# Axial stage of a four-layer image kernel: unit sums taken by ScalarE and put in place by GpSimd; ends of the first attention altered

### What is the reference?

```python
def _L0_conv_ref(x, W1, W3, W5, Wdw, Wproj, temperature):      # 8 heads of 32 channels, 4096 pixels
    ...
    q, k = (l2n(q), l2n(k))
    attn = jnp.einsum('bhnc,bhmc->bhnm', q, k) * temperature
    attn = jax.nn.softmax(attn, axis=-1)
    o = jnp.einsum('bhnm,bhmc->bhnc', attn, v)
    ...
def _L3_conv_ref(x, mask_h, mask_w, Wq, bq, Wk, bk, Wv, bv, Wlepe, blepe, Wo, bo):   # 8 heads of 32
    ...
    attn_w = jax.nn.softmax(jnp.einsum('bhqnd,bhknd->bhnqk', qr, kr) + mask_w[None, None], axis=-1)
    v1 = jnp.einsum('bhnqk,bhknd->bhqnd', attn_w, vr)
    attn_h = jax.nn.softmax(jnp.einsum('bqwnd,bkwnd->bwnqk', qr, kr) + mask_h[None, None], axis=-1)
    out = jnp.einsum('bwnqk,bkwnd->bqwnd', attn_h, v1)
    out = out.reshape(B, H, W, C) + lepe
    return out @ Wo.T + bo
```

### What does the change do?

In the axial stage ScalarE copies a unit's sums out of PSUM with one plain move into a buffer set aside; GpSimd then copies them into V (passes 0 and 1) or adds them to L (passes 2 and 3), two operations a unit, and its three earlier transposing copies are put between these. The last unit stays with VectorE. All items' probabilities are moved by VectorE, and in every pass four of the eight moves of turned values are ScalarE's. The buffer of masked scores has two places instead of three. In the first attention the first columns of the stacks are loaded ahead of the rest, the exponentials' function is called once early, and the scores and exponentials made ahead past the last group, with the load for them, are left out. The output weights are allotted after the linear step instead of ahead of it (not shown). The output weights are allotted after the linear step instead of ahead of it (not shown).

```diff
...
-                def load(head, s):
+                def load_columns(head, s, q_columns, k_columns, sem):
                     at = head * HD
                     for i, (a, b) in enumerate(((0, 0), (0, 1), (1, 0), (1, 1))):
                         part = slice(i * HD, (i + 1) * HD)
-                        sp.dma_start(qs[part, s, :], parts_dram[0, a, ds(at, HD), :]).then_inc(loaded[s], 16)
-                        sp.dma_start(ks[part, s, :], parts_dram[1, b, ds(at, HD), :]).then_inc(loaded[s], 16)
+                        sp.dma_start(qs[part, s, q_columns], parts_dram[0, a, ds(at, HD), q_columns]).then_inc(sem, 16)
+                        sp.dma_start(ks[part, s, k_columns], parts_dram[1, b, ds(at, HD), k_columns]).then_inc(sem, 16)
+
+                def load_v(head, s):
                     sp.dma_start(vs[s][:, :, :].rearrange("p m c -> p (m c)"),
                                  vt_dram[ds(head, 1), :, :].rearrange("h p n -> (h p) n")).then_inc(v_loaded[s], 16)
...
-                load(0, 0)
+                def load(head, s):
+                    load_columns(head, s, slice(0, PX), slice(0, PX), loaded[s])
+                    load_v(head, s)
+
+                load_columns(0, 0, slice(0, Q_FIRST), slice(0, K_FIRST), begun)
+                load_columns(0, 0, slice(Q_FIRST, PX), slice(K_FIRST, PX), loaded[0])
+                load_v(0, 0)
                 load(1, 1)
...
-                    if s == 0:
-
-                        load(0, 0)
-                sp.wait_ge(loaded[0], 16 * LOADS * (HEADS // 2 + 1))
-                sp.wait_ge(v_loaded[0], 16 * (HEADS // 2 + 1))
...
-                def tiles(g, s, nb, s_next, nb_next, next_loaded=None):
...
                     for mt in range(MT):
-                        ahead = mt + LAG
+                        ahead = min(mt + LAG, MT) if last else mt + LAG
                         if ahead == MT and next_loaded is not None:
                             pe.wait_ge(loaded[s_next], next_loaded)
-                        pe.wait_ge(exped, g * MT + (ahead - 1))
+                        pe.wait_ge(exped, g * MT + (max(ahead - 1, mt + 1)))
                         if ahead < MT:
                             scores(s, nb, ahead)
-                        else:
+                        elif not last:
                             scores(s_next, nb_next, ahead - MT)
...
-                pe.wait_ge(loaded[0], 16 * LOADS)
+                pe.wait_ge(begun, 16 * LOADS)
                 for mt in range(LAG):
                     if mt >= 2:
                         pe.wait_ge(exped, mt - 1)
                     scores(0, 0, mt)
+                pe.wait_ge(loaded[0], 16 * LOADS)
...
@@ -975,8 +983,14 @@
                                 pe.wait_ge(v_loaded[s], hp * 16 + 16)
                             if nb < NNB - 1:
                                 tiles(g, s, nb, s, nb + 1)
+                            elif last and s == 1:
+                                tiles(g, s, nb, s, nb, last=True)
                             else:
                                 tiles(g, s, nb, 1 - s, 0, (hp + (1 + s)) * (16 * LOADS))
+
+                with pe.Fori(0, HEADS // 2 - 1) as hp:
+                    pair(hp, False)
+                pair(HEADS // 2 - 1, True)
...
                 act.wait_ge(tstep, 5)
+                act.activation(spare[:, 2:3], shift[:, 0:1], ACT.Exp)
...
-
-                for mt in range(LAG - 2):
-                    act.wait_ge(scored, NG * MT + mt + 1)
-                    act.wait_ge(summed, NG * MT + mt + 1 - R)
-                    act.wait_ge(added, NG * FOURS * ADDS + adds_until(mt) - R // FOUR * ADDS)
-                    exp(NG, 0, mt)
...
-        s = n.sb("s", [P, R, CH])
+        s = n.sb("s", [P, 2, CH])
+        aside = n.sb("lines_aside", [P, 2, 2, CH])
...
+        COPY_AFTER = (UNITS - 1, UNITS, 2 * UNITS - 1)
...
                 use_of_v[p + 1, GROUP_AT.index(i % NI)] = len(by)
-                by.append("act" if p + 1 == NP - 1 else "dve")
+                by.append("act" if i % 2 == 1 else "dve")
             use_of_item[i] = len(by)
-            by.append("act" if passes[p][1] == 1 and i % 2 == 1 else "dve")
+            by.append("dve")
...
-                for k, (dst, src) in enumerate(COPIES):
+                def copy(k):
+                    dst, src = COPIES[k]
                     pool.wait_ge(scored, NI if k < 2 else 2 * NI)
                     if k:
                         pool.wait_ge(permuted, UNITS * k)
@@ -2086,6 +2099,22 @@
                         pool.tensor_copy(turned_lines(dst)[:, u * UNIT:(u + 1) * UNIT, :],
                                          padded(src, SIDE).rearrange("p y x -> p x y")[:, u * UNIT:(u + 1) * UNIT, :]
                                          ).then_inc(permuted, 1)
+
+                for unit in range(NP * UNITS - 1):
+                    p, u = divmod(unit, UNITS)
+                    b, d = passes[p]
+                    pool.wait_ge(taken, unit + 1)
+                    for par in range(2):
+                        own = slice(u * UNIT + par, (u + 1) * UNIT, 2)
+                        got = aside[:, unit % 2, par, :]
+                        if d == 0:
+                            dst = V_[:, b, :].rearrange("p (x y) -> p y x", y=SIDE)[:, own, :]
+                            pool.tensor_copy(dst, got.rearrange("p (y x) -> p y x", x=SIDE)).then_inc(line, 1)
+                        else:
+                            dst = L[:, b, :].rearrange("p (y x) -> p x y", x=SIDE)[:, own, :]
+                            pool.tensor_tensor(dst, got.rearrange("p (x y) -> p x y", y=SIDE), dst, ALU.add).then_inc(line, 1)
+                    if unit in COPY_AFTER:
+                        copy(COPY_AFTER.index(unit))
             @block.tensor
             def _(pe):
@@ -2133,9 +2162,7 @@
                         for g in range(GROUPS - 2, GROUPS):
                             wait_moved(pe, use_of_v[p, g])
                     if j == 0 and unit >= 2:
-                        pe.wait_ge(line, 2 * min(unit - 1, CB * UNITS))
-                        if unit - 1 > CB * UNITS:
-                            pe.wait_ge(added, 2 * (unit - 1 - CB * UNITS))
+                        pe.wait_ge(taken, unit - 1)
...
-                        ins = act.activation(e[:, i % R, at], s[:, i % R, at], ACT.Exp, bias=mx[:, i % R, g:g + 1],
+                        ins = act.activation(e[:, i % R, at], s[:, i % 2, at], ACT.Exp, bias=mx[:, i % R, g:g + 1],
...
-                def lines(i):
-
-                    p, u, j = items[i]
-                    b, d = passes[p]
-                    act.wait_ge(product, i + 1)
-                    for par in range(2):
-                        dst = V_[:, b, :].rearrange("p (x y) -> p y x", y=SIDE)[:, u * UNIT + par:(u + 1) * UNIT:2, :]
-                        act.activation(dst, ps_v[:, (p * UNITS + u) % 2, par, :].rearrange("p (y x) -> p y x", x=SIDE),
-                                       ACT.Identity).then_inc(line, 1)
+                def take(unit):
+
+                    act.wait_ge(product, HPB * (unit + 1))
+                    if unit >= 2:
+                        act.wait_ge(line, 2 * (unit - 1))
+                    act.activation(aside[:, unit % 2, :, :], ps_v[:, unit % 2, :, :], ACT.Identity).then_inc(taken, 1)
...
                     exp(i)
-                    if i:
-                        if group_at(i - 1):
-                            move_v(*group_at(i - 1))
-                        move(i - 1)
-                    if i >= 2 and items[i - 1][2] == 0 and passes[items[i - 2][0]][1] == 0:
-                        lines(i - 2)
-                move(N - 1)
+                    if i and group_at(i - 1):
+                        move_v(*group_at(i - 1))
+                    if i >= 2 and items[i - 1][2] == 0:
+                        take((i - 1) // HPB - 1)
...
-                    if i >= R:
-                        dve.wait_ge(exped, i - R + 1)
+                    if i >= 2:
+                        dve.wait_ge(exped, i - 1)
...
-                    if by[use] == "dve":
-                        dve.wait_ge(turned, use + 1)
-                        if i >= 2:
-                            dve.wait_ge(product, i - 1)
-                        dve.tensor_copy(pt[:, i % 2, :], ps_t[:, use % 2, :]).then_inc(moved["dve"], 1)
+                    dve.wait_ge(turned, use + 1)
+                    if i >= 2:
+                        dve.wait_ge(product, i - 1)
+                    dve.tensor_copy(pt[:, i % 2, :], ps_t[:, use % 2, :]).then_inc(moved["dve"], 1)
...
+                    dve.wait_ge(line, 2 * (i // HPB))
...
-                    if i >= 2 and items[i - 1][2] == 0 and passes[items[i - 2][0]][1] == 1:
-                        add_lines(i - 2)
...
```

More of the change, by code:

```diff
@@ L815 @@
 SCORE_RANGE = 60.0
+Q_FIRST = PARTS * QC
+K_FIRST = 8 * P
 MT = PX // P
@@ L852, in attention @@
         loaded = [n.sem(f"stack_loaded{i}") for i in range(2)]
+        begun = n.sem("first_columns_loaded")
```

(28 more changed lines are left out.)

### What does the profiler show before the change?

One profiled execution on the slowest core, in us unless ns is written; L12 is line 12 of the kernel. 1 busy time (PEld: TensorE's weight loads), 2 busy tenths in 40 slices (PEclk: granted clock), 3 DMA queues, 4 the chain that ended last, 5 costly groups with the idle time before them and its releaser, 6 DMA issues. The chain is left out here.

```text
span 2730.0 us, 63987 instructions
## 1 busy us (share of the span) xinstructions
PE 2477.3 (91%) x26266; PEld 1398.2 (51%) x26266; DVE 2096.8 (77%) x2529; ACT 1598.1 (59%) x2495; POOL 301.8 (11%) x317
## 2 busy tenths in 40 slices
PE   6999999599999999999999978757898889989887
PEld 2444444355555554555566644423444465657774
DVE  7999999688988888888889864349999931028884
ACT  3011111199999999999999930325555531127882
POOL 0000000000000000000000000037677600002100
PEclk9999999799999999999999988777999999988898
DMA  5132330330101010110101021279999930010003
GB/s 190 52 136 107 119 114 31 101 106 5 46 5 46 5 45 15 36 35 16 46 5 46 7 81 55 60 245 409 406 406 401 375 129 18 23 32 3 3 3 124
DMA packets 93182, 278.69 MB, mean 102 GB/s; under 512 B 12816, under 2 KB 36640, under 8 KB 88752
## 3 DMA queue, kind: packets, MB, share of 16 engines
q0 software_dynamic: 41760, 151.55, 14.1%
q1 hardware_dynamic: 37656, 102.12, 12.4%
q10 hardware_dynamic: 13504, 21.11, 2.2%
HBM read 232.11 MB, written 38.42 MB: 99 GB/s over the span
## 5 line engine op out<-in xcount | busy, mean ns | idle before, releaser
L988 ACT ACTIVATE att_exp<-att_scores,att_affine_now 128x1368 f32<-128x1368 f32 x771 | 1035.0, 1402 | 13.1 <-PE att_scores L919 12.4
L919 PE MATMUL att_scores<-att_q_stack,att_k_stack 128*32 128x456 f16 x9276 | 820.3, 359 | 26.2 <-DMA att_k_stack<-unit_parts 17.1
L953 PE MATMUL att_pv<-att_exp,att_v_stack 128*32 128x456 f32 x4608 | 774.1, 548 | 0.2 <-issue 0.2
L1050 DVE TENSOR_TENSOR att_exp_sum<-att_exp_sum,att_exp 128x1368 f32<-128x1368 f32 x384 | 607.9, 1583 | 19.8 <-ACT att_exp L988 2.1
L919 PEld LDWEIGHTS att_scores<-att_q_stack,att_k_stack 128*32 128x32 f16 x9276 | 347.7, 96 | 396.7 <-ACT att_exp L988 211.2
L933 PE MATMUL att_pv<-att_exp_sum,att_pick 128*32 128x456 f32 x1158 | 539.6, 548 | 0.0
L402 PE MATMUL conv_pm<-conv_points,conv_w_points 128*128 128x504 f32 (+2 forms) x928 | 396.4, 587 | 0.7 <-ACT conv_stage L492 0.7
L1046 DVE TENSOR_TENSOR att_exp_sum<-att_exp 128x1368 f32<-128x1368 f32 x192 | 304.0, 1583 | 113.2 <-ACT att_exp L988 113.2
L1654 POOL DMA_INDIRECT dcn_gathered<-corner_table,corners_index x288 | 270.8, 940 | 160.5 <-issue 64.6
L402 PEld LDWEIGHTS conv_pm<-conv_points,conv_w_points 128*128 128x128 f32 x928 | 174.7, 190 | 222.4 <-issue 220.8
L1709 DVE SCALAR_TENSOR_TENSOR dcn_ps_v<-dcn_gathered,corners_weight,dcn_ps_v 128x256 f32<-128x256 f32 x576 | 238.7, 483 | 33.6 <-ACT dcn_ps_v L1666 33.3
(11 more groups left out here) (247 smaller groups left out, 2502.5 us busy)
## 6 DMA issues: line engine op xcount, KB each, us to landing
conv_w_even<-in_w_v SPq DMA_DIRECT2D x12, 960.0 KB, 4.8
att_q_stack<-unit_parts SPq DMA_DIRECT2D x36, 256.0 KB, 5.9
att_k_stack<-unit_parts SPq DMA_DIRECT2D x36, 256.0 KB, 6.7
unit_parts<-conv_stage ACTq DMA_DIRECT2D x8, 1024.0 KB, 4.0
corner_table<-off_x_turned SPq DMA_DIRECT2D x32, 256.0 KB, 4.0
conv_w_odd<-in_w_v SPq DMA_DIRECT2D x12, 640.0 KB, 5.9
conv_w_even<-in_w_k SPq DMA_DIRECT2D x12, 384.0 KB, 3.0
att_v_stack<-v_turned SPq DMA_DIRECT2D x9, 512.0 KB, 9.5
```

Of the source, the lines that this page charges most:

```text
L919: mm = pe.matmul(sc[k:k + HD, mt % 2, c, 0:QC], ks[:, s, mt * P + k:mt * P + k + HD], qs[:, s, BEGIN[nb] + c * QC:BEGIN[nb] + (c + 1) * QC ...
L953: mm = pe.matmul(pv[c * HD:(c + 1) * HD, slot, 0:QC], vs[s][:, mt, :], e[:, mt % R, c, :], start=mt == 0, stop=mt == MT - 1)
L988: act.activation(e[:, mt % R, :, :], sc[:, mt % 2, :, 0:QC], ACT.Exp, scale=rate, bias=cur[:, slot, 1:2]).then_inc(exped, 1)
L1050: dve.tensor_tensor(t, t, e[:, at + k, :, :], ALU.add).then_inc(added, 1)
```

### How long did it take before?

| | before |
|---|---|
| median of three runs | 2725.36 us |
| profiled execution, own time / span | 2731.78 us / 2730.0 us |
| granted TensorE clock, mean over the span | 0.943 |
| busy over the span: PE, DVE, ACT, POOL | 2477.3, 2096.8, 1598.1, 301.8 us |
| first attention: ACT exponentials, line 988 | 771, 1.402 us each, 548.5 to 1595.1 us |
| axial stage, 2574 to 2634 us: PE, DVE, ACT, POOL busy | 55.33, 46.35, 52.91, 0.00 us, clock 0.86 |
| axial stage, 2445 to 2510 us: PE, DVE, ACT, POOL busy | 55.67, 53.60, 53.85, 13.93 us, clock 0.83 |

### What did the forecast say?

No axial engine was seen idle for long; TensorE, busy 55.3 of 60 us, capped gains. Axial gains of 5 and 10 us, less 5 for GpSimd, plus 4 and 2 from the first attention, made 16: 2709 us, range 2693 to 2725.

### What happened to the run time?

New time over old: 0.9886, so faster.

The changed kernel takes 2694.14 us (median of four runs, 2692.77 to 2699.76) against 2723.31 us; the ratio is 0.9886, 95% interval 0.9862 to 0.9911, so it is faster by 24 to 38 us.

The account below looks back on a forecast made before the run.

Parts of the forecast that it names:

- the first attention's term: First attention: 4 us gained at its start, where TensorE waited 17.06 us for its stacks, and 2 us at its end.
- 10 us net from the axial stage: Axial stage: 5 us from the first two passes, 10 from the last two, 5 given back through GpSimd.
- The start: Start of the first attention: first columns may come 6 us earlier, the rest and the values land as before; 4 us gained.
- The end: End of the first attention: three exponentials of 1.40 us go, but VectorE's last sums end then too; 2 us gained.
- Passes 2 and 3: Last two axial passes: VectorE loses 17 us of adds, gains 11 us of moves; its 2.4 us stop goes; 10 us gained.
- ScalarE's moves: Last two axial passes: ScalarE loses 9.3 us of moves and some value moves, gains about 8 us of plain moves.
- Passes 0 and 1: First two axial passes: ScalarE about 9 us less, value moves return 4.7, the 13.5 us product wait stays; 5 us gained.
- GpSimd's cost: Axial stage: thirty GpSimd operations of at least 1.1 us slow perhaps five to eight of VectorE's scalings; 5 us back.
- The way to slower: Axial stage: slow GpSimd adds cost VectorE 30 us against some 20 gained, 2736 us; slower by over 0.5% given 0.08.

### Why was the prediction wrong in size: the mechanism held, and the first attention's term was mis-sized?

The prediction said 2709 us, 16 us less than before, with 10 us net from the axial stage (5 from passes 0 and 1, 10 from passes 2 and 3, 5 given back because GpSimd slows VectorE) and 6 us from the first attention (4 at its start, 2 at its end). The kernel became 29 us faster by the medians, 2723.31 to 2694.14 us. That is near the low end of the range that was given, 2693 to 2725 us.

**Main cause.** The gain has two halves. The changed axial stage without the rest made the kernel 14.0 us faster by the medians, 12 to 27 by the interval; 10 were forecast. The other half, 14.3 us between that kernel and the whole change, is the first attention's; 6 were forecast. The axial half comes from VectorE's stop of 2.4 us a unit for its two adds, which left the loop of the items in passes 2 and 3. With the adds alone put back on VectorE the kernel took 2714.92 us, 20.8 us more, its axial stage was as long as before (260.7 us; 260.3 before, 238.8 after), and ScalarE's waits for the maxima in these passes rose from 3.9 to 37.8 us. The 20.8 us need not be the price of the adds alone: in that run VectorE also kept all moves of probabilities, and the granted clock was lower.

**The step that failed: the first attention's 6 us.** The profiles give 13.9 us, in three parts. The start gave 7.4 us from the stage's first load to the first group's sums, where 4 were forecast; put back alone it cost 5.7 us in the medians and 6.6 in the profile. The prediction held that the first columns would come 6 us earlier, and that the later columns and the values, landing as before, would take 2 of them back. In the trace ScalarE ran five exponentials while they landed and then stood for only 1.4 us. It had stood there for 1.1 us before too. The prediction's sum also left out the early call of the exponentials' function: its load of 1.28 us stood between the first scores and the first exponential before and lies ahead of the scores after. So the first scores began 6.5 us earlier and the first exponential 7.7 us. The end gave 2.5 us, where 2 were forecast; it was not put back by itself (from the start of the last exponential that is used to the sums' move it went from 8.7 to 6.2 us; before, that start is worked out as 1595.1 less three periods of 1.34 us). The third part, 4.0 us between, the sum put at nothing, without a reason: one turn of TensorE's loop over pairs of heads. At each turn TensorE stood for 2.2 to 2.6 us and ScalarE, which has no slack there, for 3.0 to 4.2 us; the change wrote the last pair out, and three such stops became two (11.2 us of ScalarE's waits became 7.2). With the remaining two turns written out as well both stops vanished, and the kernel took 2685.55 us, 8.6 us less than the changed one (the waits that vanished sum to 7.2 us). It could have been read beforehand: the kernel before shows TensorE's 7.2 us of idle time in three pieces under "issue", and the diff moves the loop's end. The Trainium skill, Advanced Engine Details and Errata, section Control Flow Timing, gives about 108 ns for a compare-and-branch; the stops in this trace, 2.2 to 2.6 us, are some twenty times that, so the branch's own time doesn't account for them. At every stop of the kernel before, blocks of instructions were loaded in quick succession, three in 9 us where one in 8.2 us is usual, the first about as the stop began; with all turns written out no such three are left. This fits a TensorE that waits for the instructions at the head of its loop, but the trace doesn't name the engine that a block is for, so that cause is likely and not shown.

**Passes 2 and 3: right in mechanism and in direct size.** VectorE's timeline, before, shows the two adds of each unit, just ahead of an item's mask (2609.32). Where the granted clock was 1.00, a unit of the kernel before took 13.2 to 13.7 us, from the adds at 2606.93 to those at 2634.38 and from 2648.62 to 2661.86:

```profile
...
2606.93 2.36 DVE L2262 TENSOR_TENSOR image_x<-axial_ps_v,image_x 128x512 f32<-128x512 f32 x2
2609.32 0.69 DVE L2225 TENSOR_TENSOR axial_s<-axial_ps_s,axial_in_mask 128x512 f32<-128x512 f32 x1
...
2620.67 2.33 DVE L2262 TENSOR_TENSOR image_x<-axial_ps_v,image_x 128x512 f32<-128x512 f32 x2
...
2634.38 2.35 DVE L2262 TENSOR_TENSOR image_x<-axial_ps_v,image_x 128x512 f32<-128x512 f32 x2
...
2648.62 2.33 DVE L2262 TENSOR_TENSOR image_x<-axial_ps_v,image_x 128x512 f32<-128x512 f32 x2
...
2661.86 2.35 DVE L2262 TENSOR_TENSOR image_x<-axial_ps_v,image_x 128x512 f32<-128x512 f32 x2
...
```

In VectorE's timeline of the changed kernel, without them and also at 1.00, it takes 12.3 to 13.1 us from one unit's scaling to the same one of the next:

```profile
...
2585.32 1.07 DVE L2249 TENSOR_TENSOR axial_e<-axial_e,axial_sum 128x512 f32<-128x512 f32 x1
...
2598.39 1.07 DVE L2249 TENSOR_TENSOR axial_e<-axial_e,axial_sum 128x512 f32<-128x512 f32 x1
...
2611.30 0.89 DVE L2249 TENSOR_TENSOR axial_e<-axial_e,axial_sum 128x512 f32<-128x512 f32 x1
...
2623.64 0.92 DVE L2249 TENSOR_TENSOR axial_e<-axial_e,axial_sum 128x512 f32<-128x512 f32 x1
...
2636.01 0.89 DVE L2249 TENSOR_TENSOR axial_e<-axial_e,axial_sum 128x512 f32<-128x512 f32 x1
...
```

In the mean that is 13.6 against 12.7 us, 0.9 us a unit. The changed unit holds a scaling that GpSimd's adds stretched by 0.2 to 0.4 us, which the prediction counted apart; with it the estimate is 1.1 to 1.3 us a unit, 9 to 10 us over eight units, near the prediction's 10. The pair of profiles shows 17.4 us (135.1 to 117.7). The rest comes together with a difference in the granted clock, 0.81 and 0.87 before and 0.97 and 0.94 after. In the kernel before, items at the lower level took 4.3 to 5.4 us (from 2668.7 to 2683.1 us) where they take 2.6 to 3.6 at full clock, the adds left out. This share changes from run to run: the same axial code took 238.8, 244.0, 248.8 and 234.5 us in four profiles. Whether VectorE's stops caused the lower clock was not tested by itself; with the adds back, passes 2 and 3 had 0.84 and 0.74.

**ScalarE's moves: rightly given no gain of their own in the sum.** With the old sharing of the moves and the rest of the change the kernel took 2699.78 us, and passes 2 and 3 took 119.3 us against 117.7. Freeing ScalarE was not what gave the time.

**Passes 0 and 1: about right.** They went from 125.2 to 121.1 us, and to 115 to 124 in the other profiles of the same code; 5 us were forecast before GpSimd's share.

**GpSimd's cost: charged too high.** Five microseconds were to be given back because GpSimd stretches VectorE's scaling. The scaling took 52.6 us in all against 49.7, 2.9 us more over the stage, so no more than that can have come back this way. GpSimd's timeline after shows a unit's two copies, the longer transposing copies, and a unit's two adds:

```profile
...
2483.18 2.20 POOL L2112 COPY axial_in_v<-axial_lines_aside 128x512 f32<-128x512 f32 x2 [10.50 <-ACT axial_lines_aside L2217]
...
2497.58 8.63 POOL L2099 COPY axial_in_q<-axial_in_k 128x1024 f32<-128x1024 f32 x4
...
2595.55 3.37 POOL L2115 TENSOR_TENSOR image_x<-axial_lines_aside,image_x 128x512 f32<-128x512 f32 x2 [9.71 <-ACT axial_lines_aside L2217]
...
```

The changed kernel's VectorE timeline during the transposing copies:

```profile
...
2498.56 1.51 DVE L2249 TENSOR_TENSOR axial_e<-axial_e,axial_sum 128x512 f32<-128x512 f32 x1
2500.00 0.68 DVE L2238 TENSOR_TENSOR axial_s<-axial_ps_s,axial_in_mask 128x512 f32<-128x512 f32 x1
2500.71 0.69 DVE L2242 TENSOR_REDUCE axial_max<-axial_s 128x8 f32<-128x512 f32 x1
2501.31 0.68 DVE L2257 COPY axial_prob_turned<-axial_ps_t 128x512 f32<-128x512 f32 x1
...
2502.14 2.23 DVE L2249 TENSOR_TENSOR axial_e<-axial_e,axial_sum 128x512 f32<-128x512 f32 x1
...
```

The scaling, which reads two operands from SBUF, is stretched to 1.51 and 2.23 us; the mask's add out of PSUM, the maximum and the copy beside it stay at 0.68 to 0.69. These copies stood in the kernel before as well. The new short copies of about 1.1 us stretched none, but hardly met one: each unit's pair begins as a scaling ends or just after it (2483.18 us beside a scaling from 2482.79 to 2483.48) and is over before the next. That they were free is a matter of where they fell, which the prediction had not worked out. A pair of adds stretched one scaling each, to 0.89 to 1.07 us. The Trainium skill, Trainium Architecture — The Big Picture, section What this means for kernel authors, says that VectorE and GpSimd share a pair of ports under an exclusive lock; the stretched scalings agree, and the mask's add, the maximum and the copy beside them, at 0.68 to 0.69 us, show that here it reached only part of VectorE's work.

**The way to slower, in which GpSimd's adds take several times its copies and cost 30 us on VectorE:** it did not come. Its strided add took 1.65 us where the copy took 1.12, and a unit's pair ended 9 us or more before the next unit's began.

### What carries over to other kernels?

Where engines pass items round a loop, look for work that comes once a unit as one block on the engine that sets the pace: moving the block cost little here on an engine that idles between units, even a slower one. Before costing a diff, read which loops it reshapes: idle time under "issue" at even distances in the profile can be a turn of a loop; here each turn written out gave its stop back, because the engine behind it had no slack.

### What did the runs show of the hardware?

A turn of TensorE's loop over a body of six groups of 32 tiles left TensorE idle for 2.2 to 2.6 us, and no instruction of the trace covers it; blocks of instructions were loaded about as the gap began and as it ended. Written out, there is no gap. In the axial stage GpSimd's copies and adds stretched only VectorE's scaling, which reads two SBUF operands, from 0.69 to as much as 2.23 us. One plain move of 128x1024 by ScalarE out of PSUM took 1.023 us, less than one strided move of half the size in the kernel before (1.118 us).
